# Adaptive layer norm, attention and routed experts: the last batch in two halves of its rows, its sums inverted by way of TensorE

## What was changed

In every unit the transfers that put the maxima's rows into the stacked operand are issued from ScalarE's queue, behind tiles 7 and 20, instead of from SyncE's. The last batch is worked in two halves of 512 rows. Steps named z... belong to the last batch and stand inside its last two units: in the last one the first half's sums, their inversion, the normalisation, four tiles of projection, norm and modulation. The rest is in TAIL; a name with @0 or @1 works on one half of the tokens. For the last unit, TensorE turns the sums to [128 queries, 4 heads], VectorE inverts them, TensorE spreads them over each head's 32 partitions in psS, and VectorE multiplies and adds the pair. VectorE also modulates the last batch. The scatters of the batch before it move from the last unit to the one before. Routing functions take a half, and count, route and place only its tiles; the counts go on from the first half to the second.

```diff
 
-EVERY = [(2, "parts1"), (4, "M1"), (5, "evac1"), (5, "turned1"), (13, "recip"), (14, "parts0"), (16, "evac0"),
-         (16, "M0"), (18, "turned0"), (22, "normal")]
+EVERY = [(2, "parts1"), (4, "M1"), (5, "evac1"), (5, "turned1"), (7, "rows1"), (13, "recip"), (14, "parts0"), (16, "evac0"),
+         (16, "M0"), (18, "turned0"), (20, "rows0"), (22, "normal")]
 POST = {0: [(8, "wos"), (25, "O0"), (27, "O1"), (28, "R0"), (29, "s20"), (30, "O2"), (32, "O3"), (33, "R1"),
             (34, "s21"), (35, "a20"), (35, "O4"), (37, "n20"), (37, "O5")],
...
 
+SCATTER = [(2 + 4 * t, f"scat{t}") for t in range(NT)]
+LAST = {2: SCATTER + [(4, "zwos")],
+        3: [(18, "sums0"), (18, "inv0"), (20, "spread0"), (21, "div0"), (24, "add0"), (26, "zO0"), (27, "zO1"), (28, "zR0"), (28, "zs20"),
+            (29, "zO2"), (30, "zO3"), (31, "zR1"), (31, "zs21"), (32, "za20"), (34, "zn20"), (35, "zn21"),
+            (36, "zn22"), (37, "zn23"), (37, "scale0")]}
+TAIL = ["sums1", "inv1", "spread1", "div1", "add1", "T2a", "T2b", "O4", "O5", "G@0", "R2", "s22", "GT@0", "route0@0", "O6", "O7", "R3",
+        "s23", "a21", "gapexp@0", "route1@0", "route2@0", "n24", "n25", "n26", "n27", "C@0", "notes@0", "scale1a",
+        "slots0@0", "slots1@0", "scat0", "scat1", "scat2", "scat3", "scale1b", "T2c", "T2d", "G@1", "GT@1",
+        "route0@1", "gapexp@1", "route1@1", "route2@1", "C@1", "notes@1", "slots0@1", "slots1@1", "scat4", "scat5",
+        "scat6", "scat7"]
+
+
 def steps(b, g):
 
     last = (b, g) == (B - 1, NU - 1)
-    out = [x for x in EVERY if not (last and x[1] in ("parts0", "M0", "turned0"))
+    out = [x for x in EVERY if not (last and x[1] in ("parts0", "M0", "turned0", "rows0"))
            and not ((b, g) == (0, 0) and x[1] in ("evac1", "recip", "normal"))]
-    if b:
+    if b == B - 1 and g in LAST:
+        out += LAST[g]
+    elif b:
         out += POST.get(g, [])
     else:
...
                                  rows[2 * n * w:2 * n * w + count // 8]).then_inc(stk_ready[s][ch], 16)
 
-            def max_rows(u, hf):
-                emptied(sp, (f"M{hf}", u))
-                cols = slice(BANK * hf, BANK * (hf + 1))
-                for part in range(2):
-                    sp.dma_start(stk[MROW + part:MROW + part + 1, u % 2, 0, :, cols],
-                                 mT[HU * part:HU * part + HU, cols]).then_inc(mrow_ready[u % 2][hf], 16)
-
             def sums_to(u):
                 sp.wait_ge(pv_copied, u * 2 + 2)
                 sp.dma_start(io["sums"], attnT[DK - u % 2:P:32, u % NA]).then_inc(sums_out, 16)
@@ -464,7 +491,6 @@
             weights_in()
             for w in (0, 1):
                 stack(0, 1, w, 0)
-            max_rows(0, 0)
             x_rows_in(1)
 
             for u in range(UNITS):
@@ -475,7 +501,6 @@
                     stack(*divmod(u + 1, NU), 0, 1)
                 if u:
                     sums_to(u - 1)
-                max_rows(u, 1)
                 if u:
                     sums_from(u - 1)
                     recip_to(u - 1)
@@ -483,8 +508,6 @@
                     stack(*divmod(u + 2, NU), 0, 0)
                 if u:
                     recip_from(u - 1)
-                if ahead:
-                    max_rows(u + 1, 0)
                 if g == 1 and b:
                     rows_out(b - 1)
                 if (b, g) == (1, 2):
@@ -500,11 +523,6 @@
                     x_rows_in(2)
                 elif u == 1:
                     gates_in()
-            last = UNITS - 1
-            sums_to(last)
-            sums_from(last)
-            recip_to(last)
-            recip_from(last)
             sp.wait_ge(pv_done, UNITS * UT + NPROB)
             for c in range(RING):
...
 
             def scatter(b, t):
-                if t == 0:
+                if b == B - 1 and t % 4 == 0:
+                    pool.wait_ge(slot_ready, b + t // 4 + 1)
+                    pool.wait_ge(h2m_ready, b * 2 + t // 4 + 1)
+                elif t == 0:
                     pool.wait_ge(slot_ready, b + 1)
                     pool.wait_ge(h2m_ready, b * 2 + 2)
                 for ch in range(TOPK):
@@ -609,9 +637,6 @@
                         disp[:, :], bass.IndirectOffsetOnAxis(ap=slotb[:, ch, t:t + 1], axis=0),
                         h2[:, t], None, bounds_check=TRASH - 1, oob_is_err=False,
                     ).then_inc(scattered, 16)
-                if t == NT - 1:
-                    pool.wait_ge(scattered, (b + 1) * (NT * TOPK * 16))
-                    pool.sem_inc(h2_free, 1)
 
             root(0, 0, 0)
...
-                if name == "O0":
-                    normalise(UNITS - 1)
+            for name in TAIL:
                 do(name, B, 0)
+            pool.wait_ge(scattered, B * (NT * TOPK * 16))
 
...
                                   blank[0:1, 0, 0:D]).then_inc(zero_out, 16)
+
+            def max_rows(u, hf):
+                emptied(act, (f"M{hf}", u))
+                cols = slice(BANK * hf, BANK * (hf + 1))
+                for part in range(2):
+                    act.dma_start(stk[MROW + part:MROW + part + 1, u % 2, 0, :, cols],
+                                 mT[HU * part:HU * part + HU, cols]).then_inc(mrow_ready[u % 2][hf], 16)
...
+                        act.wait_ge(scattered, (b - 1) * (NT * TOPK * 16))
                     normed(b - 1, n, 1, h2[:, n, 0:D])
                 elif name[:4] == "zero":
                     blank_out(int(name[4]))
-                elif name == "gapexp":
-                    act.wait_ge(gap_ready, b)
-                    nc.scalar.activation(gap[:, 1], gap[:, 0], ACT.Exp).then_inc(gap_exp, 1)
+                elif base == "gapexp":
+                    act.wait_ge(gap_ready, b + (hf or 0))
+                    ts = tiles_in(hf)
+                    nc.scalar.activation(gap[:, 1, ts], gap[:, 0, ts], ACT.Exp).then_inc(gap_exp, 1)
+                elif name in ("rows0", "rows1"):
+                    ahead, hf = half_of(name)
+                    max_rows(unit(b, g) + ahead, hf)
                 elif name == "evac1":
                     evac_O(unit(b, g) - 1, 1)
                 elif name == "evac0":
...
+                    ins = v.tensor_tensor(seqb[:], counts[:, nt * E:nt * E + E], seqb[:], ALU.add)
+                    if hf is None:
+                        ins.then_inc(bank_free[bank], 1)
+                        emptied(dve, ("C", b))
+                    else:
+                        step(ins)
+
+                    v.tensor_scalar(rw[:, 1, ts], rw[:, 0, ts], float(CAP), None, ALU.is_le)
+                    step(v.tensor_tensor(rw[:, 2, ts], rw[:, 0, ts], wide(ebase[:].unsqueeze(1), 1, nt), ALU.add))
+                    step(v.tensor_tensor(rw[:, 0, ts], rw[:, 1, ts], rw[:, 2, ts], ALU.mult))
                 else:
                     for ch in range(TOPK):
-                        ins = v.tensor_tensor(rw[:, 2 + ch], rw[:, 0], oh[:, ch], ALU.mult)
+                        ins = v.tensor_tensor(rw[:, 2 + ch, ts], rw[:, 0, ts], oh[:, ch, ts], ALU.mult)
                     step(ins)
                     for ch in range(TOPK):
-                        ins = v.tensor_reduce(slotf[:, ch], rw[:, 2 + ch], AX.X, ALU.add)
+                        ins = v.tensor_reduce(slotf[:, ch, ts], rw[:, 2 + ch, ts], AX.X, ALU.add)
                     step(ins)
-                    v.tensor_scalar_add(slotb[:], slotf[:], float(TRASH)).then_inc(slot_ready, 1)
+                    v.tensor_scalar_add(slotb[:, :, ts], slotf[:, :, ts], float(TRASH)).then_inc(slot_ready, 1)
+
+            def invert(hf):
+                dve.wait_ge(turned_sums, hf + 1)
+                w = NT // 2 * HU
+                v.reciprocal(inverse[:, hf].rearrange("p t i -> p (t i)"),
+                             psS[:, 2, w * hf:w * (hf + 1)]).then_inc(inverse_ready, 1)
+
+            def divide(hf):
+
+                dve.wait_ge(spread_ready, hf + 1)
+                at = attnT[:, (UNITS - 1) % NA, BANK * hf:BANK * (hf + 1)]
+                step(v.scalar_tensor_tensor(out=at, in0=at, scalar=upper[:], in1=psS[:, hf], op0=ALU.mult,
+                                            op1=ALU.mult))
+
+            def last_pair(hf):
+                dve.wait_ge(attn_ready, UNITS - 1)
+                cols = slice(BANK * hf, BANK * (hf + 1))
+                pair, odd = attnT[:, (UNITS - 2) % NA, cols], attnT[:, (UNITS - 1) % NA, cols]
+                v.tensor_tensor(pair, pair, odd, ALU.add).then_inc(add_done, 1)
+
+            def last_scale(t0, n):
+
+                dve.wait_ge(xn_ready[1], (B - 1) * NT + t0 + n)
+                at = h2[:, t0:t0 + n, 0:D]
+                step(v.tensor_tensor(at, at, wide(modrow[:, B - 1:B, 2], 1, n), ALU.mult))
+                ins = v.tensor_tensor(at, at, wide(modrow[:, B - 1:B, 0], 1, n), ALU.add)
+                if (t0 + n) % 4 == 0:
+                    ins.then_inc(h2m_ready, 1)
...
-                mm(psM[:, bank, 0:NT * E], tri[:], label[:].rearrange("p t e -> p (t e)"), start=True, stop=False)
```

(166 more changed lines are left out.)

85 lines of the change are left out of this document (46 added, 39 removed).

## The program it belongs to

```python
# x [4, 1024, 256], 16 heads of 16, 8 experts, the best 2 of them, capacity 640 per expert
h = layernorm(x) * (1 + ca) + sa
x = x + ga * attention(h)            # rotary embedding, causal softmax, Wo
h = layernorm(x) * (1 + cb) + sb
logits = h @ Wg + bg
top_v, top_i = top_k(logits, 2)
label = one_hot(top_i, 8).sum(axis=1)
seq = cumsum(label, axis=0) * label  # over all 4096 tokens, in their order
valid = (seq > 0) & (seq <= 640)
disp[expert, seq - 1] = h            # for the valid ones
out = (silu(disp @ W1) * (disp @ W2)) @ W3
y = (softmax(top_v)[:, :, None] * out_of_the_two_experts).sum(axis=1)
x = x + gb * y
```

## The kernel as it stood

| | us |
|---|---|
| median of 3 runs (1247.93 to 1251.75) | 1250.44 |
| the profiled execution, its own time | 1245.89 |
| its span | 1244.1 |
| busy: TensorE, VectorE, ScalarE, GpSimd | 1029.5, 744.5, 594.6, 504.1 |
| end of the last unit (copy of psO) | 783.96 |
| first scatter of the last batch begins | 837.92 |
| first slots of an expert turned by TensorE | 868.17 |
| TensorE's matmuls waiting for the maxima's rows (stk<-mT) between 90 and 765 | 14.7, in 7 waits |
| TensorE busy from 820 to 840, from 840 to 860 (of 20) | 5.06, 0.00 |

### One profiled run, no edit

How to read it: one execution, slowest core, us unless ns; L and a number is a source line. 1 busy time by engine, 2 the same in 40 slices (tenths; PEclk the granted TensorE clock), 3 DMA queues, 4 the chain that set the end, 5 groups by cost and what they waited for, 6 DMA issues and landing times. The chain is left out here.

```text
span 1244.1 us, 19358 instructions
## 1 busy us (share of the span) xinstructions
PE 1029.5 (83%) x6932; PEld 640.2 (51%) x6932; DVE 744.5 (60%) x1639; ACT 594.6 (48%) x1163; POOL 504.1 (41%) x665
## 2 busy tenths in 40 slices
PE   6389898988998988998888898420999999999996
PEld 3143243434333334333334331210999999999996
DVE  6579586686786685786575881121645745744642
ACT  3126565564655564665564666021634533633531
POOL 5403165234365544466534437334141341242142
PEclk9789898998998998998898998755899999999998
DMA  4546332211223321222321211212544543543321
GB/s 143 154 137 222 81 101 86 62 51 40 71 84 119 107 68 40 70 85 87 99 69 39 71 36 43 81 35 68 161 85 120 144 94 102 154 100 87 90 43 22
DMA packets 84064, 110.43 MB, mean 89 GB/s; under 512 B 11952, under 2 KB 71743, under 8 KB 83970
## 3 DMA queue, kind: packets, MB, share of 16 engines
q1 hardware_dynamic: 64176, 75.45, 20.0%
q0 software_dynamic: 13888, 27.70, 9.9%
q10 hardware_dynamic: 5906, 6.06, 1.4%
HBM read 74.89 MB, written 37.28 MB: 90 GB/s over the span
## 5 line engine op out<-in xcount | busy, mean ns | idle before, releaser
L850 DVE TENSOR_REDUCE mx<-psS 128x1 f32<-128x512 f32 (+3 forms) x608 | 379.7, 657 | 184.9 <-PE psS L1118 99.7
L717 ACT ACTIVATE ring<-psT 128x512 f32<-128x512 f32 (+1 forms) x608 | 333.1, 575 | 236.8 <-PE psT L1131 233.4
L1131 PE MATMUL psT<-stk 98*128 98x512 bf16 (+3 forms) x768 | 234.0, 341 | 38.4 <-ACT ring L717 21.9
L1115 PE MATMUL psS<-stk 96*128 96x512 bf16 (+3 forms) x768 | 241.2, 338 | 27.6 <-DMA stk<-scr 20.8
L1434 PE MATMUL psH<-dT,w_hi 128*128 128x320 f32 x1024 | 233.7, 312 | 1.5 <-DVE dT L1499 1.5
L647 POOL TENSOR_SCALAR_AFFINE_SELECT ring<-ring 128x128 f32<-128x128 f32 (+2 forms) x352 | 120.4, 355 | 226.0 <-ACT ring L717 218.7
L1131 PEld LDWEIGHTS psT<-stk 98*128 98x128 bf16 x768 | 67.6, 98 | 231.1 <-ACT ring L717 151.4
L1154 PE MATMUL psO<-ring,va 128*32 128x512 f32 (+7 forms) x1536 | 172.2, 522 | 14.4 <-POOL ring L647 10.6
L1434 PEld LDWEIGHTS psH<-dT,w_hi 128*128 128x128 f32 x1024 | 174.4, 189 | 1.9 <-issue 1.8
L1397 POOL DMA_INDIRECT out<-eo,place x40 | 62.5, 1563 | 242.7 <-DVEq L1543 235.4
L1434 PE MATMUL psH<-dT,w_lo 128*128 128x320 f32 x512 | 158.6, 310 | 0.0
(11 more groups left out here) (146 smaller groups left out, 1280.8 us busy)
## 6 DMA issues: line engine op xcount, KB each, us to landing
ring<-in_w SPq DMA_DIRECT2D x48, 512.0 KB, 4.0
stk<-scr SPq DMA_DIRECT2D x64, 192.0 KB
scr<-parts POOLq DMA_DIRECT2D x12, 768.0 KB, 4.2
stk<-scr SPq DMA_DIRECT2D x64, 128.0 KB
disp<-attnT ACTq DMA_DIRECT2D x8, 660.0 KB
dx<-disp SPq DMA_DIRECT2D x8, 660.0 KB, 5.6
stk<-scr SPq DMA_DIRECT2D x64, 64.0 KB
rsum<-rsums_d SPq DMA_DIRECT2D x64, 64.0 KB
```

Source lines behind the costliest of these rows:

```text
L717: nc.scalar.activation(prob[:, (u * UT + n) % NPROB, 0:w], psT[:, n % 2, 0:w], ACT.Exp, scale=DK ** -0.5).then_inc(exp_done, 1)
L850: v.tensor_reduce(mx[:, s, heads[0]:heads[0] + nh, i], psS[:, k % NS, 0:w * nh].rearrange("p (h w) -> p h w", h=nh), AX.X, ALU.max).then_i ...
L1115: ins = mm(out, stk[0:MROW, s, 0, h, P * i:P * (i + 1)], stk[0:MROW, s, 1, h, a:e], start=True, stop=not diag)
L1131: ins = mm(out, stk[:, s, 1, h, P * j:P * (j + 1)], stk[:, s, 0, h, a:e], start=True, stop=True)
```

## Forecast, written ahead of the run

The last batch's chain of dependent steps was taken to bound the kernel, no engine being full. Terms -8 - 24 + 5 = -27 us, with +2 net for the maxima's rows, led to 1226 us, 8 in 10 between 1213 and 1239.

## On the chip

Faster: a run takes 2.7% less time than it did.

The changed kernel took 1215.65 us (median of 4 runs, 1212.91 to 1219.67) beside 1249.38 us of the kernel before: a ratio of 0.9731, 95% interval 0.9705 to 0.9756, 33.7 us less. In a second timing it was 1212.66 us beside 1251.02 us: 0.9681, interval 0.9647 to 0.9715, 38.4 us less.

A forecast was written before the change was run, and what follows sets the result against it.

The forecast's parts named there:

- the wrong sign: Attention, maxima's rows moved from SyncE's to ScalarE's queue: forecast as +2 us net, a loss.
- about 6 us: Tail: time from the last evacuation until the second half is normalised, instead of 14.5 us; a gain of 8 us.
- Some 36 us instead of 60.4: Tail, first projection to last scatter: first half's scatters run beneath the second half's routing; 24 us less.
- instead of 13: Tail, within the 36 us: four projections, statistics, root and ScalarE's norm take 13 us.
- 10 for turning, gate and routing: Tail, within the 36 us: turning and gate 5 us, routing of half the tiles 5 us.
- The 39 us that I read off: Tail of the kernel before: projection, norm, modulation and routing lead to the first scatter at 837.92, 39 us.
- The last unit grows by 5 us: Last unit: first half's steps bring TensorE about 5 us projection and some 3 us sums and spreading; growth +5 us.
- my sum: Whole kernel: -8 for normalisation, -24 for the later tail, +5 for the unit, -27 us; the rows' +2 net apart.
- They save part of TensorE's 14.7 us of waits for them; I take +2 net.: Attention: maxima's rows' issues, 1.19 us per two, stand between ScalarE's exponentials 31 times but save some waits; +2 us net.
- The strongest way to a slower kernel: Attention: each pair of issues holds up exponentials fully, 31 x 1.19 = 37 us, giving 1260 us; slower had chance 0.04.

## Looking back

### Why the prediction was right, and where one step missed

I forecast 1226 us, between 1213 and 1239 us; 1215.65 us was measured, near the lower end. In the second timing the changed kernel took 1212.66 us, just below the range: that the range held is in part luck. The main cause of the 33.7 us is the shorter chain of steps of the last batch. From ScalarE's copy of the last unit's first half to the last scatter it took 93.61 us before and 63.79 us after. By the traces it comes in three steps. Turning the last sums by way of TensorE instead of through DRAM gives 9.6 us, 7.0 of them the shorter wait in front of the projection (alone it made the kernel 12.4 us faster, ratio 0.9901, 0.9864 to 0.9938). Moving the first half's steps into the unit gives 8 to 10 us (without that the changed kernel took 1225.71 us against 1212.66 us). The 10.1 us between are three things that no run took apart in full: the two halves, VectorE's modulation (2 to 4 us by one trace), and the scatters of the batch before that left the unit (its second half took 16.39 us without them and 18.55 us with them). That leaves an estimated 4 to 6 us for the halves. A second cause, the maxima's rows on ScalarE's queue, is worth another 5 to 13 us, and that one I had with the wrong sign.

- Second half normalised "about 6 us" after the last evacuation instead of 14.5 us: 5.54 us. Right.
- "Some 36 us instead of 60.4" from the projection to the end of the last scatter: 36.7 against 60.3 us. Right, and for the reason given: the first half's eight scatters, 806.32 to 816.74 us, run beneath the second half's gate and routing. Single terms were off both ways and evened out: 11.5 us instead of 13 up to the end of ScalarE's norm, 11.8 us instead of 10 for turning, gate and routing. (The 39 us that I read off from the projection to the first scatter of the kernel before are 40.1; no sum uses them.)
- The last unit grows by 5 us: from copy to copy of its two halves it took 19.78 us before and 22.52 us after, but only 16.39 us when the first half's steps were kept out. So they cost it 6.1 us, close to my 5. The rest is the move of GpSimd's sixteen scatters of the batch before to the unit in front, which my sum left out. That unit grew by about 3 us, from 29.3 to 29.8 us (from the last copy of the unit in front to its own) to 32.7 to 33.0 us. The last unit's first half shrank, from 9.3 to 12.2 us to 7.7 to 7.8, and so did its second half, from 18.6 to 20.8 us to the 16.39 us above. Over both units it took 56.79 us with the scatters moved and the first half's steps kept out, and 57.55, 61.23 and 61.60 us in the three kernels with the scatters in their old place. So the move seems to give 1 to 5 us, say 3; no run had it alone.
- **The step that failed: "They save part of TensorE's 14.7 us of waits for them; I take +2 net."** The maxima's rows on ScalarE's queue, alone on top of the kernel before, made it 9.2 us faster (ratio 0.9926, 0.9893 to 0.9959). In the changed kernel, putting them back on SyncE's queue cost 10.8 us (1223.48 against 1212.66 us). I had charged ScalarE for the issues, 1.19 us for a pair, and given little for the waits. Neither held. TensorE's matmuls waited 19.5 us for ScalarE before and 20.1 us with the rows moved. ScalarE has room for the issues: in the kernel before, its exponentials waited for TensorE's matmuls 216 times, 221 us in all, between 95 and 764 us. The waits for the rows fell from 14.7 to 9.4 us, and behind a shorter wait TensorE kept its clock: the same 47 matmuls of one place took 6.50 us at a granted clock of 1.00 instead of 8.94 us at 0.70. The waits for the rows also differ between traces of the same attention code. In the kernel before, with SyncE's queue, they were 14.7 us and in another trace of that attention 17.8 us, with ScalarE's 9.4 us; in the changed kernel they were 22.5 us with SyncE's queue and 15.8 to 16.8 us with ScalarE's. Within each kernel ScalarE's queue is the better one, but the changed kernel's waits are no shorter than the 14.7 us of the kernel before. How the 9 us split over the whole kernel stays open. The strongest way to a slower kernel, 31 times 1.19 us, falls with it.

With -9 in place of +2 and an estimated -3 for the scatters my sum would have been -39 us; 33.7 and 38.4 us were measured in the two timings. The profiled pair's 28.6 us are less because the kernel before was profiled 3.5 us under its median and the changed kernel 1.7 us over its own. The changed kernel's profiled execution was 5.1 us late at the first copy of psO. That is no effect of the change: a kernel that differs from it only in the last unit and behind was not late (last section).

What stays open: the share of VectorE's modulation. With GpSimd doing it again the kernel took 1219.60 us against 1212.66 us, with intervals of the ratios that overlap (0.9702 to 0.9770, 0.9647 to 0.9715); its trace shows 2 to 4 us. Open too is what the halves and the moved scatters bring by themselves. That putting the rows back on SyncE's queue cost 10.8 us by the medians but 1 to 4 us by the traces goes with which executions were traced, the fastest of four with SyncE's queue (1217.92 us) and the slowest of four with ScalarE's (1218.40 us).

### What to carry to other kernels

Where a batch has no successor to hide its last steps under, split its rows: the first part goes under the work still running, and its slow ending (here 10 us of scatters) under the second part's. Before costing a small transfer by how long its issue takes, look at what stands in its queue and who waits at its other end; an engine that mostly waits for others, as ScalarE did here, can issue it for next to nothing. When a wait of TensorE is costed, look at the granted clock behind it too: 2.83 us of extra wait cost 5.27 us at one place here. And compare single traces by their stretches, not by their spans.

### What the runs showed of the hardware

**A wait costs TensorE its clock.** Behind a wait of 4.16 us for the maxima's rows a 512-column matmul took 0.61 us instead of 0.39 us for the next 4 us, the granted clock going between its two levels, 2.4 and 1.2 GHz; behind 1.33 us it stayed at 2.4 GHz. The other six traces agree at this place: behind waits of 4.57, 3.48 and 2.43 us the mean granted clock of the next 6 us was 0.64, 0.50 and 0.72, behind 1.58, 1.53 and 1.38 us it was 1.00. The Trainium skill, "TensorE: Matmul & The Clock Gate", section "HAM oscillation — how this bites in real kernels", describes the same for a kernel in which every group of matmuls waits for a transfer: each next group starts at half rate. This trace agrees, with 2.44 us lost behind that one wait (8.94 against 6.50 us).

**Which engine issues a small transfer changed when it arrived.** From the first issue to the matmul that needed the rows it took 7.66 us on SyncE's queue (592.84 to 600.50), where six larger transfers and one for the sums had been issued just before, and 5.31 us on ScalarE's (591.21 to 596.52). The Trainium skill, "DMA: Bandwidth & Descriptors", section "Issuing engines are not separate DMA queues", says that issuing on several engines saves only the time to initiate. By that rule the gain here would be the 0.5 us of the earlier issue; the trace has 2.35 us more, and the measurement decides. The same page's section "Queues, rings and completion order" has each transfer engine take turns between the queues of different issuing engines. That fits, as a small transfer on a queue of its own need not wait for the whole backlog of the other. The other places fit too. In the kernel before, the six larger transfers had been issued 1.4 us before the rows at 132 and at 600 us (where GpSimd's scatters ran too), and issue to matmul took 5.91 and 7.66 us; at 264 us they were 2.8 us ahead and it took 4.14 us, at 452 us 4.6 us ahead and 2.59 us. With the rows moved it took 5.2 to 5.4 us wherever TensorE waited for them, 5.22 us at 264 us. So ScalarE's queue gave an arrival that hardly varied, later than SyncE's where little stood in front and earlier where much did. That the backlog is the cause stays argued: no run varied it by itself.

**Executions of the same code reached the first copy of psO up to 4.8 us apart.** All these kernels run the same projections in front of it, and yet it came at 99.94 to 105.05 us. It goes with how long the eight projection matmuls took that begin at 33.4 to 35.1 us, and loosely with the granted clock from 36 to 44 us of the profiled execution:

| kernel | granted clock, 36 to 44 us | eight matmuls, us | first copy of psO |
|---|---|---|---|
| before | 0.92 | 3.70 | 99.94 |
| changed | 0.68 | 6.69 | 105.05 |
| changed, once more | 0.70 | 6.61 | 104.83 |
| changed, rows back on SyncE's queue | 0.91 | 3.70 | 100.04 |
| changed, first half behind the unit | 0.90 | 3.70 | 100.25 |
| changed, GpSimd modulates | 0.96 | 3.70 | 101.00 |
| before, rows on ScalarE's queue | 0.71 | 5.40 | 101.61 |
| before, sums by way of TensorE | 0.71 | 6.53 | 104.18 |

In the kernel before, the eight matmuls begin at 33.94 us, in the changed one at 35.13. The first scores follow at 49.64 and 51.69 us, so 2.1 of the 5.1 us are there by then and the rest comes on the way to the copy; what starts it stays open. The changed kernel and the one with its first half behind the unit are the same up to the last unit, so the difference is one between executions, and a single pair of traces can be off by 5 us in its total for no reason that lies in the change.
